# Recommender MLP on eight cores: the last quarter's relu as max(a, -b) + b, and the output in four column tiles

## The chip, the cores and the metric

The kernel runs on the eight cores of one Trainium2 chip. Every core works on its own 512 of the 4096 rows and no core waits for another. The metric is the device time of the slowest core in microseconds. The engines are named as in the profile: PE is TensorE (PEld its weight loads), DVE is VectorE, ACT is ScalarE, POOL is GpSimd and SP is SyncE; a "q" behind a name marks what the engine's sequencer does itself, such as issuing a DMA.

## The reference, cut to what matters

```python
oh = jax.nn.one_hot(z, 48).reshape(4096, 48 * 48)
x = relu(_bn(oh @ w1.T + b1, ...))            # 512 features
x = relu(_bn(x @ w2.T + b2, ...))             # 256 features
for i in range(2):
    r = x
    h = relu(_bn(x @ rw1[i].T + rb1[i], ...))
    h = _bn(h @ rw2[i].T + rb2[i], ...)
    x = relu(h + r)
y = (x @ wout.T + bout).reshape(-1)           # one number per row
```

`_bn` is a batch norm with given mean and variance; the kernel folds it into one scale and one shift per feature (`bn_scale`, `bn_shift`). All of it is float32.

## The kernel before, in words

Features lie on the 128 partitions and the core's 512 rows along the free dimension, so an activation of 256 features is two blocks (m = 0, 1) of 128 x 512. Three stages follow one another on PE. The first (L305 to L309) multiplies one-hot rows by the first layer's weights, 18 chunks of 128, each split in two float32r parts; its operands come in by DMA and are made ready by ACT (`w1_hi`) and DVE (`onehot`, `w1_lo`). The second (L311 to L320) is the dense layers up to the second residual block, each done in two halves of 256 rows so that ACT and DVE can finish one half while PE works on the other. The third is the end of the kernel, and the change is there.

In the end stage the second half of the rows is cut once more into two quarters. `tail_parts` (L166) lists a half and two quarters of 128 rows, each with its own PSUM banks. PE does the last layer for the half with `layer` (L271) and for the two quarters with `layer_by_block` (L283). For each part and each block m, DVE computes `presum`, that is product times scale plus the residual input x (L498, a SCALAR_TENSOR_TENSOR with multiply and add), and ACT computes x = relu(presum + shift) (L395). For the last quarter's block m = 1 it is DVE that does the relu, behind its own presum (L503 to L506), so that the two blocks' relus run beside each other on ACT and DVE.

The output layer has one output feature. `y_product(q, m)` (L289) multiplies one column of `wout` (128 x 1 weights) by one quarter's block of x, and leaves one PSUM row of 128 numbers; m = 0 and m = 1 add up in it. A float32 product appears in the trace as two MATMUL records with a weight load each; they are called passes here. The four rows lie in three PSUM banks (L171): quarter 0 in row 0 and quarter 1 in row `Y_ROW` = 32 of `fc1_ps[2]`, quarter 2 in row 0 of `fc1_ps[3]`, quarter 3 in row 32 of `even_ps[0]`. A row's place decides which columns of PE's array work on it: rows 0 and 32 are two column tiles. PE does quarters 0 and 1 (L330), then quarter 2 (L336), then quarter 3, whose block 0 waits for ACT and whose block 1 waits for DVE's `x_end_ready` (L342 to L345).

DVE adds the bias for quarter 0 (L509) and quarter 3 (L512), ACT for quarters 1 and 2 (L403). Each writes 128 numbers on one partition of `y_row`. SP stores the first three quarters in one DMA (L204), ACT stores the last one on its own DMA queue (L407), and SP waits for both (L206) before the program ends. All loads are issued by SP at the start, in the order of L192 to L200; `bout`, one number, goes to one partition (L199), ahead of the 1.5 MB of the dense weights (L200).

Engines wait on semaphores through `wait_ge`. Where two waits stand ahead of one instruction, the trace has one of them as an EVENT_SEMAPHORE record of its own and the other one inside the instruction.

Of the kernel before, what the change touches and what calls it, by code (L numbers as in the profile page):

```python
# [5 lines left out]
ALU = mybir.AluOpType  # L6
# [6 lines left out]
P = 128  # L13
# [66 lines left out]
def mlp_kernel(nc, z_t, w1_t, dense_t, bn_vectors, wout_t, bout, y):  # L80
    with ExitStack() as ctx:
        def sb(name, shape, dt=F32):
            return ctx.enter_context(nc.sbuf_tensor(name, shape, dt))
# [4 lines left out]
        def sem(name):  # L88
# [12 lines left out]
        bout_sb = sb("bout_sb", [1, 1])  # L101
# [18 lines left out]
        y_row = sb("y_row", [1, TB])  # L120
# [33 lines left out]
        presum_ready = [sem(f"presum{i}_ready") for i in range(BLOCKS)]  # L154
        y_summed = sem("y_summed")
        x_end_ready = sem("x_end_ready")
        y_early_ready = sem("y_early_ready")
        y_late_ready = sem("y_late_ready")
# [12 lines left out]
        y_out = [fc1_ps[2][0:1, quarters[0]], fc1_ps[2][Y_ROW:Y_ROW + 1, quarters[1]],  # L171
                 fc1_ps[3][0:1, quarters[2]],
                 even_ps[0][Y_ROW:Y_ROW + 1, quarters[3]]]
# [6 lines left out]
        def _(sp):  # L180
# [18 lines left out]
            sp.dma_start(bout_sb[:, :], bout).then_inc(bout_in, 16)  # L199
            sp.dma_start(dense_w[:, :, :], dense_t).then_inc(dense_in, 16)  # L200

            sp.wait_ge(y_early_ready, 3)
            early = slice(0, half + quarter)
            sp.dma_start(y[:, early], y_row[:, early]).then_inc(y_stored, 16)  # L204

            sp.wait_ge(y_stored, 16 * 2)  # L206
# [13 lines left out]
        def _(pe):  # L220
# [68 lines left out]
            def y_product(q, m):  # L289
                return nc.tensor.matmul(y_out[q], wout[:, m:m + 1], x[BLOCKS][:, m, quarters[q]],  # L290
                                        start=(m == 0), stop=(m == M2 - 1))
# [38 lines left out]
            for m in range(M2):  # L330

                pe.wait_ge(x_ready[BLOCKS], m + 1)
                for q in (0, 1):
                    last = y_product(q, m)
            last.then_inc(y_summed, 1)
            for m in range(M2):  # L336

                pe.wait_ge(x_ready[BLOCKS], M2 + m + 1)
                last = y_product(2, m)
            last.then_inc(y_summed, 1)  # L340

            pe.wait_ge(x_ready[BLOCKS], 2 * M2 + 1)  # L342
            y_product(3, 0)
            pe.wait_ge(x_end_ready, 1)
            y_product(3, 1).then_inc(y_summed, 1)  # L345

        @block.scalar
        def _(act):
# [31 lines left out]
            for i in range(BLOCKS):  # L380
                for n, (cols, _, odd) in enumerate(parts):
                    for m in range(M2):

                        act.wait_ge(first_summed[i], M2 * n + m + 1)
                        norm_relu(hid[i][:, m, cols], odd[m][:, cols],
                                  bn_res(i, 0) + m).then_inc(hid_ready[i], 1)
                for n, cols in enumerate([part[0] for part in
                                          (parts if i < BLOCKS - 1 else tail_parts)]):
                    for m in range(M2):
                        if i == BLOCKS - 1 and n == len(tail_parts) - 1 and m == M2 - 1:  # L390
                            continue

                        act.wait_ge(presum_ready[i], M2 * n + m + 1)
                        col = bn_res(i, 1) + m
                        nc.scalar.activation(x[i + 1][:, m, cols], presum[i][:, m, cols], ACT.Relu,  # L395
                                             bias=bn_shift[:, col:col + 1]
                                             ).then_inc(x_ready[i + 1], 1)

            act.wait_ge(bout_in, 16)
            for q in (1, 2):  # L400

                act.wait_ge(y_summed, q)
                nc.scalar.activation(y_row[:, quarters[q]], y_out[q], ACT.Identity,  # L403
                                     bias=bout_sb[:, 0:1]).then_inc(y_early_ready, 1)

            act.wait_ge(y_late_ready, 1)
            act.dma_start(y[:, quarters[3]], y_row[:, quarters[3]]).then_inc(y_stored, 16)  # L407

        @block.vector
        def _(dve):  # L410
# [79 lines left out]
            fold_batch_norm()  # L490
            for i in range(BLOCKS):
                for n, (cols, sums) in enumerate([part[:2] for part in
                                                  (parts if i < BLOCKS - 1 else tail_parts)]):
                    for m in range(M2):
# [6 lines left out]
                                                       ).then_inc(presum_ready[i], 1)  # L501

            dve.wait_ge(presum_ready[BLOCKS - 1], len(tail_parts) * M2)  # L503
            nc.vector.tensor_scalar(x[BLOCKS][:, M2 - 1, cols], presum[BLOCKS - 1][:, M2 - 1, cols],
                                    bn_shift[:, col:col + 1], 0.0, ALU.add, ALU.max
                                    ).then_inc(x_end_ready, 1)  # L506
            dve.wait_ge(bout_in, 16)
            dve.wait_ge(y_summed, 1)
            nc.vector.tensor_scalar(y_row[:, quarters[0]], y_out[0], bout_sb[:, 0:1], None,  # L509
                                    ALU.add).then_inc(y_early_ready, 1)  # L510
            dve.wait_ge(y_summed, 3)
            nc.vector.tensor_scalar(y_row[:, quarters[3]], y_out[3], bout_sb[:, 0:1], None,  # L512
                                    ALU.add).then_inc(y_late_ready, 1)
# [47 lines left out]
```

## Time and profile before

| What | us |
|---|---|
| runs of the kernel before, median of 3 | 64.89 (64.88 to 65.72) |
| the profiled execution, its own time | 64.61 |
| its span on the slowest core (core 2) | 62.8 |
| spans of the eight cores | 61.7 to 62.8 |
| end of the last output product on PE | 60.82 |

The span runs from the first to the last instruction of the slowest core; the profiled execution's own time is 1.8 us more, which lies around the span. All times in the rows below count from the start of the span of core 2. A row of a timeline has the start, the duration of the merged group, the engine, the line, the operation with output and inputs by the program's names, and the shapes; in brackets stands how long the engine was idle before it and what ended that. The end of a matmul in the trace is modelled: a pass of 128 columns is shown as 0.27 us, although the next pass may start before it has ended.

### The profile page before, as it was taken

Reading aid. Unit: us, or ns where it says so; the run is one execution under the profiler, and the core shown is the slowest. Engines: PE = TensorE matmul, PEld = TensorE weight load, DVE = VectorE, ACT = ScalarE, POOL = GpSimd, SP = SyncE. Lnnn points to the kernel's source line nnn. Section 1 sums busy time; section 2 is a strip of 40 time slices with the busy share of each in tenths; the row PEclk is TensorE's granted clock in tenths of the full one; section 3 lists DMA queues with packets and bytes.
Section 4 is the critical chain, followed back from the end, with each engine's and each line's share of the span. In section 5 each row is a group of like instructions: output and inputs, shape, how many; then the busy total and the mean of one; then the engine's idle time right before and its main releaser. Section 6 shows DMA issues by size and latency. Waiting matters only on the chain.

```text
span 62.8 us, 769 instructions; the slowest of 8 cores (61.7 to 62.8 us)
## 1 busy us (share of the span) xinstructions
PE 59.9 (95%) x276; PEld 48.0 (76%) x276; DVE 28.3 (45%) x68; ACT 26.1 (42%) x51; POOL 1.0 (2%) x7
## 2 busy tenths in 40 slices
PE   5999989999999999999999999999999999999970
PEld 1348857878888888888888888888888888889940
DVE  3459719579999899977000000000000055003880
ACT  5435044257580686010000456223056644852970
POOL 6000000000000000000000000000000000000000
PEclk9999999999999999999999999999999999999999
DMA  0399899999999995200000000000000000000000
GB/s 0 138 232 137 256 344 240 284 387 331 258 254 373 412 369 250 123 0 10 0 0 0 0 0 0 0 0 0 0 0 10 0 0 0 0 0 0 0 0 1
DMA packets 2041, 6.93 MB, mean 110 GB/s; under 512 B 484, under 2 KB 486, under 8 KB 1910
## 3 DMA queue, kind: packets, MB, share of 16 engines
q1 hardware_dynamic: 2036, 6.89, 36.0%
q8 instruction: 2, 0.03, 0.2%
q14 instruction: 1, 0.01, 0.0%
q10 hardware_dynamic: 2, 0.00, 0.0%
HBM read 6.89 MB, written 0.00 MB: 110 GB/s over the span
## 4 chain that ended last, share of the span: by engine, by line
PE 82%; DMA 10%; SPq 2%; ACT 1%; issue 1%; DVE 1%
PE fc_ps L223 47%; PE fc_ps L271 14%; PE even_ps L271 11%; DMA w_raw<-w_t 10%; PE odd_ps L271 5%; PE odd_ps L283 1%; PE fc_ps L283 1%; PE fc_ps L290 1%; SPq L184 1%; ACT w_hi L360 1%; SPq L192 1%; DVE y_row L512 1%; PE even_ps L290 1%
## 5 line engine op out<-in xcount | busy, mean ns | idle before, releaser
L223 PE MATMUL fc_ps<-onehot,w_hi 128*128 128x512 f32 x72 | 22.1, 402 | 0.2 <-ACT w_hi L360 0.2
L223 PE MATMUL fc_ps<-onehot,w_lo 128*128 128x512 f32 x72 | 21.4, 392 | 0.0
L223 PEld LDWEIGHTS fc_ps<-onehot,w_hi 128*128 128x128 f32 x72 | 13.5, 191 | 3.9 <-issue 0.8
L223 PEld LDWEIGHTS fc_ps<-onehot,w_lo 128*128 128x128 f32 x72 | 13.6, 190 | 3.2 <-DVE w_lo L435 0.2
L435 DVE TENSOR_TENSOR w_lo<-w_raw,w_hi 128x512 fp32r<-128x512 f32 (+1 forms) x21 | 12.6, 611 | 3.5 <-ACT w_hi L360 2.2
L498 DVE SCALAR_TENSOR_TENSOR presum<-even_ps,bn_scale,x 128x256 f32<-128x256 f32 x4 | 1.8, 484 | 25.2 <-PE even_ps L271 25.2
L364 ACT ACTIVATE w_hi<-w_raw 128x512 fp32r<-128x512 f32 x15 | 8.5, 623 | 6.6 <-DMA w_raw<-w_t 6.6
L350 ACT ACTIVATE h<-fc_ps,bn_shift,bn_scale 128x512 f32<-128x512 f32 x4 | 3.1, 780 | 8.9 <-PE fc_ps L223 8.9
L427 DVE TENSOR_SCALAR onehot<-z_wide,cats 128x512 fp32r<-128x512 int32 x12 | 5.8, 482 | 0.0
L395 ACT ACTIVATE x<-presum,bn_shift 128x256 f32<-128x256 f32 (+1 forms) x9 | 3.9, 471 | 3.3 <-DVE presum L498 3.2
L360 ACT ACTIVATE w_hi<-w_raw 128x256 fp32r<-128x256 f32 x6 | 2.1, 408 | 5.1 <-DMA w_raw<-w_t 5.1
L271 PE MATMUL odd_ps<-x,dense_w 128*128 128x256 f32 x16 | 3.8, 379 | 0.0
L271 PE MATMUL fc_ps<-x,dense_w 128*128 128x256 f32 x16 | 3.8, 379 | 0.0
L271 PE MATMUL even_ps<-hid,dense_w 128*128 128x256 f32 x16 | 3.8, 379 | 0.0
L427 DVE TENSOR_SCALAR onehot<-even_ps,cats 128x512 fp32r<-128x512 f32 x5 | 3.7, 745 | 0.0
L271 PE MATMUL fc_ps<-h,dense_w 128*128 128x256 f32 x16 | 3.6, 379 | 0.0
L271 PE MATMUL even_ps<-h,dense_w 128*128 128x256 f32 x16 | 3.6, 379 | 0.0
L271 PEld LDWEIGHTS even_ps<-h,dense_w 128*128 128x128 f32 x16 | 3.0, 190 | 0.4
L271 PEld LDWEIGHTS odd_ps<-x,dense_w 128*128 128x128 f32 x16 | 3.0, 190 | 0.4
L271 PEld LDWEIGHTS fc_ps<-h,dense_w 128*128 128x128 f32 x16 | 3.0, 190 | 0.4
L271 PEld LDWEIGHTS fc_ps<-x,dense_w 128*128 128x128 f32 x16 | 3.0, 190 | 0.4
L271 PEld LDWEIGHTS even_ps<-hid,dense_w 128*128 128x128 f32 x16 | 3.0, 190 | 0.4
(54 smaller groups left out, 33.7 us busy)
## 6 DMA issues: line engine op xcount, KB each, us to landing
w_raw<-w_t SPq DMA_DIRECT2D x4, 768.0 KB, 13.4
dense_w<-dense_t SPq DMA_DIRECT2D x1, 1536.0 KB, 18.6
w_raw<-w_t SPq DMA_DIRECT2D x4, 256.0 KB, 4.9
w_raw<-w_t SPq DMA_DIRECT2D x1, 512.0 KB, 9.2
z_wide<-z_t SPq DMA_DIRECT2D x2, 256.0 KB
vectors<-bn_vectors SPq DMA_DIRECT2D x1, 35.0 KB, 15.7
z_rows<-z_t SPq DMA_DIRECT2D x1, 32.0 KB, 1.7
wout<-wout_t SPq DMA_DIRECT2D x1, 1.0 KB, 15.3
```

Source lines behind the costliest of these rows:

```text
L184: sp.dma_start(w1_raw[:, chunks, :], w1_t[rows, :].rearrange("(p c) h -> p c h", c=W1_LOADS[i])).then_inc(w1_in[i], 16)
L223: return nc.tensor.matmul(fc1_ps[m][:, :], w[:, k, cols], onehot[:, k % SLOTS, :], start=first, stop=last)
L271: last = nc.tensor.matmul(out_ps[m][:, cols], dense_w[:, w_chunk + k, m * P:(m + 1) * P], src[:, k, cols], start=(k == 0), stop=(k == k_ch ...
L283: last = nc.tensor.matmul(out_ps[m][:, cols], dense_w[:, w_chunk + k, m * P:(m + 1) * P], src[:, k, cols], start=(k == 0), stop=(k == k_ch ...
L290: return nc.tensor.matmul(y_out[q], wout[:, m:m + 1], x[BLOCKS][:, m, quarters[q]], start=(m == 0), stop=(m == M2 - 1))
L350: return nc.scalar.activation(out, sums, ACT.Relu, bias=bn_shift[:, col:col + 1], scale=bn_scale[:, col:col + 1])
L360: nc.scalar.activation(w1_hi[:, k, cols], w1_raw[:, k, cols], ACT.Copy).then_inc(w1_hi_ready, 1)
L364: nc.scalar.activation(w1_hi[:, k, :], w1_raw[:, k, :], ACT.Copy).then_inc(w1_hi_ready, 1)
L395: nc.scalar.activation(x[i + 1][:, m, cols], presum[i][:, m, cols], ACT.Relu, bias=bn_shift[:, col:col + 1]).then_inc(x_ready[i + 1], 1)
L427: nc.vector.tensor_scalar(onehot[:, k % SLOTS, :], indices, cats[:, cg:cg + 1], None, ALU.is_equal).then_inc(onehot_ready, 1)
L435: nc.vector.tensor_tensor(w1_lo[:, k, cols], w1_raw[:, k, cols], w1_hi[:, k, cols].bitcast(F32), ALU.subtract).then_inc(w1_lo_ready, 1)
L498: nc.vector.scalar_tensor_tensor(presum[i][:, m, cols], sums[m][:, cols], bn_scale[:, col:col + 1], x[i][:, m, cols], ALU.mult, ALU.add).t ...
```

## The change

The last quarter is no longer relu(a + b) with a = product times scale and b = x + shift, but max(a, -b) + b, which is the same number. `minus_x` = -(x + shift) is made by DVE while it waits in the second block. At the end DVE computes `clipped` = max(product times scale, minus_x) straight from PSUM, in one SCALAR_TENSOR_TENSOR for each block, and PE adds up wout times clipped and -wout times minus_x; so b is multiplied apart, with `minus_wout`, which DVE makes once. The relus of the last quarter on ACT and DVE go.

The four output rows lie in rows 0, 32, 64 and 96 of one bank, four column tiles. PE does the three finished quarters and the minus product for each block, then the two products of `clipped`. One DVE instruction adds the bias for all four rows at once, on all 128 partitions (those between are not used), and one DMA of SP stores four rows of 128 numbers. `bout` is therefore loaded to 128 partitions. ACT does neither a bias nor a store any more.

```diff
@@ -98,7 +98,8 @@
         cats = sb("cats", [P, CGROUPS])
         vectors = sb("vectors", [P, 5, BN_COLS])
         wout = sb("wout", [P, M2])
-        bout_sb = sb("bout_sb", [1, 1])
+        minus_wout = sb("minus_wout", [P, M2])
+        bout_sb = sb("bout_sb", [P, 1])
         bn_scale = sb("bn_scale", [P, BN_COLS])
         bn_shift = sb("bn_shift", [P, BN_COLS])
         bn_tmp = sb("bn_tmp", [P, 4, BN_COLS])
@@ -117,7 +118,9 @@
         x = [sb(f"x{i}", [P, M2, TB]) for i in range(BLOCKS + 1)]
         hid = [sb(f"hid{i}", [P, M2, TB]) for i in range(BLOCKS)]
         presum = [sb(f"presum{i}", [P, M2, TB]) for i in range(BLOCKS)]
-        y_row = sb("y_row", [1, TB])
+        minus_x = sb("minus_x", [P, M2, quarter])
+        clipped = sb("clipped", [P, M2, quarter])
+        y_rows = sb("y_rows", [P, quarter])
 
         fc1_ps = [psum(f"fc1_ps{m}") for m in range(M1)]
         even_ps = [psum(f"even_ps{m}") for m in range(M2)]
@@ -152,10 +155,11 @@
         hid_ready = [sem(f"hid{i}_ready") for i in range(BLOCKS)]
         second_summed = [sem(f"second_summed{i}") for i in range(BLOCKS)]
         presum_ready = [sem(f"presum{i}_ready") for i in range(BLOCKS)]
+        minus_wout_ready = sem("minus_wout_ready")
+        minus_x_ready = sem("minus_x_ready")
+        clipped_ready = sem("clipped_ready")
         y_summed = sem("y_summed")
-        x_end_ready = sem("x_end_ready")
-        y_early_ready = sem("y_early_ready")
-        y_late_ready = sem("y_late_ready")
+        y_ready = sem("y_ready")
         y_stored = sem("y_stored")
 
 
@@ -168,9 +172,7 @@
         quarters = [slice(i * quarter, (i + 1) * quarter) for i in range(4)]
 
 
-        y_out = [fc1_ps[2][0:1, quarters[0]], fc1_ps[2][Y_ROW:Y_ROW + 1, quarters[1]],
-                 fc1_ps[3][0:1, quarters[2]],
-                 even_ps[0][Y_ROW:Y_ROW + 1, quarters[3]]]
+        y_ps = fc1_ps[2]
 
         z_ps = even_ps[0]
 
@@ -196,14 +198,15 @@
                     load_z_wide(1 + Z_WIDE_BEHIND.index(i))
             sp.dma_start(vectors[:, :, :], bn_vectors).then_inc(vectors_in, 16)
             sp.dma_start(wout[:, :], wout_t).then_inc(wout_in, 16)
-            sp.dma_start(bout_sb[:, :], bout).then_inc(bout_in, 16)
+            sp.dma_start(bout_sb[:, :], bout.partition_broadcast(P)).then_inc(bout_in, 16)
             sp.dma_start(dense_w[:, :, :], dense_t).then_inc(dense_in, 16)
 
-            sp.wait_ge(y_early_ready, 3)
-            early = slice(0, half + quarter)
-            sp.dma_start(y[:, early], y_row[:, early]).then_inc(y_stored, 16)
-
-            sp.wait_ge(y_stored, 16 * 2)
+            sp.wait_ge(y_ready, 1)
+            sp.dma_start(y.rearrange("o (q c) -> (o q) c", q=4),
+                         y_rows[0:3 * Y_ROW + 1:Y_ROW, :]
+                         ).then_inc(y_stored, 16)
+
+            sp.wait_ge(y_stored, 16)
 
         @block.gpsimd
         def _(pool):
@@ -286,9 +289,9 @@
                                                 stop=(k == k_chunks - 1))
                     last.then_inc(summed, 1)
 
-            def y_product(q, m):
-                return nc.tensor.matmul(y_out[q], wout[:, m:m + 1], x[BLOCKS][:, m, quarters[q]],
-                                        start=(m == 0), stop=(m == M2 - 1))
+            def y_product(q, weights, rows, m, first=False, last=False):
+                return nc.tensor.matmul(y_ps[q * Y_ROW:q * Y_ROW + 1, :quarter],
+                                        weights[:, m:m + 1], rows, start=first, stop=last)
 
             one_w = nc.const_aps.tensor(1.0, [P, P], BF16)
             one_rows = nc.const_aps.tensor(1.0, [P, TB], BF16)
@@ -327,22 +330,19 @@
                                second_summed[end])
 
             pe.wait_ge(wout_in, 16)
+            pe.wait_ge(minus_wout_ready, 1)
+            pe.wait_ge(minus_x_ready, M2)
             for m in range(M2):
 
-                pe.wait_ge(x_ready[BLOCKS], m + 1)
-                for q in (0, 1):
-                    last = y_product(q, m)
+                pe.wait_ge(x_ready[BLOCKS], M2 + m + 1)
+                for q in range(3):
+                    y_product(q, wout, x[BLOCKS][:, m, quarters[q]], m, m == 0, m == M2 - 1)
+                y_product(3, minus_wout, minus_x[:, m, :], m, first=(m == 0))
+            for m in range(M2):
+
+                pe.wait_ge(clipped_ready, m + 1)
+                last = y_product(3, wout, clipped[:, m, :], m, last=(m == M2 - 1))
             last.then_inc(y_summed, 1)
-            for m in range(M2):
-
-                pe.wait_ge(x_ready[BLOCKS], M2 + m + 1)
-                last = y_product(2, m)
-            last.then_inc(y_summed, 1)
-
-            pe.wait_ge(x_ready[BLOCKS], 2 * M2 + 1)
-            y_product(3, 0)
-            pe.wait_ge(x_end_ready, 1)
-            y_product(3, 1).then_inc(y_summed, 1)
 
         @block.scalar
         def _(act):
@@ -385,26 +385,14 @@
                         norm_relu(hid[i][:, m, cols], odd[m][:, cols],
                                   bn_res(i, 0) + m).then_inc(hid_ready[i], 1)
                 for n, cols in enumerate([part[0] for part in
-                                          (parts if i < BLOCKS - 1 else tail_parts)]):
+                                          (parts if i < BLOCKS - 1 else tail_parts[:-1])]):
                     for m in range(M2):
-                        if i == BLOCKS - 1 and n == len(tail_parts) - 1 and m == M2 - 1:
-                            continue
 
                         act.wait_ge(presum_ready[i], M2 * n + m + 1)
                         col = bn_res(i, 1) + m
                         nc.scalar.activation(x[i + 1][:, m, cols], presum[i][:, m, cols], ACT.Relu,
                                              bias=bn_shift[:, col:col + 1]
                                              ).then_inc(x_ready[i + 1], 1)
-
-            act.wait_ge(bout_in, 16)
-            for q in (1, 2):
-
-                act.wait_ge(y_summed, q)
-                nc.scalar.activation(y_row[:, quarters[q]], y_out[q], ACT.Identity,
-                                     bias=bout_sb[:, 0:1]).then_inc(y_early_ready, 1)
-
-            act.wait_ge(y_late_ready, 1)
-            act.dma_start(y[:, quarters[3]], y_row[:, quarters[3]]).then_inc(y_stored, 16)
 
         @block.vector
         def _(dve):
@@ -488,9 +476,12 @@
                 make_onehot(k)
                 split_lo(k, slice(0, HD1), w1_in[LOAD_OF_CHUNK[k]], pieces_through(k))
             fold_batch_norm()
+            dve.wait_ge(wout_in, 16)
+            nc.vector.tensor_scalar(minus_wout[:, :], wout[:, :], -1.0, None,
+                                    ALU.mult).then_inc(minus_wout_ready, 1)
             for i in range(BLOCKS):
                 for n, (cols, sums) in enumerate([part[:2] for part in
-                                                  (parts if i < BLOCKS - 1 else tail_parts)]):
+                                                  (parts if i < BLOCKS - 1 else tail_parts[:-1])]):
                     for m in range(M2):
 
                         dve.wait_ge(second_summed[i], M2 * n + m + 1)
@@ -499,18 +490,29 @@
                                                        bn_scale[:, col:col + 1], x[i][:, m, cols],
                                                        ALU.mult, ALU.add
                                                        ).then_inc(presum_ready[i], 1)
-
-            dve.wait_ge(presum_ready[BLOCKS - 1], len(tail_parts) * M2)
-            nc.vector.tensor_scalar(x[BLOCKS][:, M2 - 1, cols], presum[BLOCKS - 1][:, M2 - 1, cols],
-                                    bn_shift[:, col:col + 1], 0.0, ALU.add, ALU.max
-                                    ).then_inc(x_end_ready, 1)
+                if i == BLOCKS - 2:
+
+                    for m in range(M2):
+                        dve.wait_ge(x_ready[BLOCKS - 1], M2 + m + 1)
+                        col = bn_res(BLOCKS - 1, 1) + m
+                        nc.vector.tensor_scalar(minus_x[:, m, :], x[BLOCKS - 1][:, m, quarters[3]],
+                                                bn_shift[:, col:col + 1], -1.0, ALU.add, ALU.mult
+                                                ).then_inc(minus_x_ready, 1)
+
+
+            dve.wait_ge(minus_x_ready, M2)
+            cols, sums = tail_parts[-1]
+            for m in range(M2):
+
+                dve.wait_ge(second_summed[BLOCKS - 1], M2 * (len(tail_parts) - 1) + m + 1)
+                col = bn_res(BLOCKS - 1, 1) + m
+                nc.vector.scalar_tensor_tensor(clipped[:, m, :], sums[m][:, cols],
+                                               bn_scale[:, col:col + 1], minus_x[:, m, :],
+                                               ALU.mult, ALU.max).then_inc(clipped_ready, 1)
             dve.wait_ge(bout_in, 16)
             dve.wait_ge(y_summed, 1)
-            nc.vector.tensor_scalar(y_row[:, quarters[0]], y_out[0], bout_sb[:, 0:1], None,
-                                    ALU.add).then_inc(y_early_ready, 1)
-            dve.wait_ge(y_summed, 3)
-            nc.vector.tensor_scalar(y_row[:, quarters[3]], y_out[3], bout_sb[:, 0:1], None,
-                                    ALU.add).then_inc(y_late_ready, 1)
+            nc.vector.tensor_scalar(y_rows[:, :], y_ps[:, :quarter], bout_sb[:, 0:1], None,
+                                    ALU.add).then_inc(y_ready, 1)
 
 
 def kernel(**inputs):
```

## Rows read from the trace of the kernel before

**Rows 1.** The page: share of each engine over the span, and the granted clock.
```profile
PE 59.9 (95%) x276; PEld 48.0 (76%) x276; DVE 28.3 (45%) x68; ACT 26.1 (42%) x51; POOL 1.0 (2%) x7
...
PEclk9999999999999999999999999999999999999999
```

**Rows 2.** The chain that ended last, from 40 us on: start, us, what.
```profile
57.89 0.89 PE fc_ps L283 x8
58.78 0.89 PE odd_ps L283 x8
59.67 0.64 PE fc_ps L290 x9
...
60.64 0.20 PE even_ps L290 x2
60.83 0.03 issue
60.86 0.34 DVE y_row L512
```

**Rows 3.** The timeline of the last stage, DVE, ACT and the stores.
```profile
59.26 0.80 DVE L498 SCALAR_TENSOR_TENSOR presum<-odd_ps,bn_scale,x 128x128 f32<-128x128 f32 x2
60.10 0.29 DVE L504 TENSOR_SCALAR x<-presum,bn_shift 128x128 f32<-128x128 f32 x1
60.31 0.74 ACT L403 ACTIVATE y_row<-fc_ps,bout_sb 1x128 f32<-1x128 f32 x2 [0.26 <-PE fc_ps L290]
60.44 0.38 PE L290 MATMUL even_ps<-x,wout 128*1 128x128 f32 x2
60.86 0.34 DVE L512 TENSOR_SCALAR y_row<-even_ps,bout_sb 1x128 f32<-1x128 f32 x1 [0.19 <-PE even_ps L290]
61.08 0.26 SPq L204 DMA_DIRECT2D y<-y_row  x1
61.23 0.49 ACTq L407 DMA_DIRECT2D y<-y_row  x1
```

**Rows 4.** What SP's queue waited for: line, releaser, us, times, longest.
```profile
SPq L81 <- DMA y<-y_row: 1.1, 1, 1.1
```

**Rows 5.** Timeline of short stretches at 59.2 to 60.2 us: ACT's and DVE's last pieces.
```profile
59.20 0.40 ACT L395 ACTIVATE x<-presum,bn_shift 128x128 f32<-128x128 f32 x1
59.26 0.35 DVE L498 SCALAR_TENSOR_TENSOR presum<-odd_ps,bn_scale,x 128x128 f32<-128x128 f32 x1
59.65 0.40 ACT L395 ACTIVATE x<-presum,bn_shift 128x128 f32<-128x128 f32 x1
59.71 0.35 DVE L498 SCALAR_TENSOR_TENSOR presum<-odd_ps,bn_scale,x 128x128 f32<-128x128 f32 x1
```

**Rows 6.** Timeline of short stretches at 59.6 to 60.2 us: PE's output passes.
```profile
59.40 0.28 PE L283 MATMUL odd_ps<-hid,dense_w 128*128 128x128 f32 x1
59.60 0.28 PE L290 MATMUL fc_ps<-x,wout 128*1 128x128 f32 x2
59.60 0.39 PE L290 MATMUL fc_ps<-x,wout 128*1 128x128 f32 x4
59.82 0.39 PE L290 MATMUL fc_ps<-x,wout 128*1 128x128 f32 x4
```

**Rows 7.** Line L290 by itself: duration ns min/median/max, first and last start.
```profile
L290 PE MATMUL fc_ps<-x,wout x12: 270/272/273, 59.6 to 60.4; 128*1 128x128 f32 x12
L290 PE MATMUL even_ps<-x,wout x4: 270/270/271, 60.1 to 60.5; 128*1 128x128 f32 x4
```

**Rows 8.** Single lines of DVE by themselves, same columns as rows 7.
```profile
L427 DVE TENSOR_SCALAR onehot<-even_ps,cats x5: 742/745/747, 5.4 to 13.6; 128x512 fp32r<-128x512 f32 x5
L463 DVE TENSOR_TENSOR bn_shift<-bn_tmp,vectors x1: 175/175/175, 29.5 to 29.5; 128x14 f32<-128x14 f32 x1
L498 DVE SCALAR_TENSOR_TENSOR presum<-even_ps,bn_scale,x x4: 483/484/484, 50.6 to 57.9; 128x256 f32<-128x256 f32 x4
```

**Rows 9.** Timeline of 52 to 58 us: DVE and ACT in the second block.
```profile
52.83 0.94 ACT L395 ACTIVATE x<-presum,bn_shift 128x256 f32<-128x256 f32 x2 [0.79 <-DVE presum L498]
57.50 0.92 DVE L498 SCALAR_TENSOR_TENSOR presum<-even_ps,bn_scale,x 128x256 f32<-128x256 f32 x2 [4.27 <-PE even_ps L271]
```

**Rows 10.** Timeline of SP: the issues of the small loads and of z_rows.
```profile
0.74 0.37 SPq L192 DMA_DIRECT2D z_rows<-z_t  x1
7.96 0.68 SPq L198 DMA_DIRECT2D wout<-wout_t  x1
8.67 0.29 SPq L199 DMA_DIRECT2D bout_sb<-bout  x1
9.01 0.41 SPq L200 DMA_DIRECT2D dense_w<-dense_t  x1
```

**Rows 11.** The page: DMA issues, KB each, us from issue to landing.
```profile
dense_w<-dense_t SPq DMA_DIRECT2D x1, 1536.0 KB, 18.6
z_rows<-z_t SPq DMA_DIRECT2D x1, 32.0 KB, 1.7
wout<-wout_t SPq DMA_DIRECT2D x1, 1.0 KB, 15.3
```

**Rows 12.** Line L271 by itself: the first reading of the dense weights.
```profile
L271 PEld LDWEIGHTS even_ps<-h,dense_w x16: 188/190/190, 38.5 to 41.8; 128*128 128x128 f32 x16
```

**Rows 13.** Lines L402 and L332 by themselves: waits that stand as their own records.
```profile
L402 ACTq EVENT_SEMAPHORE  x1: 17/17/17, 60.3 to 60.3; - x1
...
L332 PEldq EVENT_SEMAPHORE  x1: 51/51/51, 58.6 to 58.6; - x1
```

## The prediction

> **What bounds the kernel now.** I read the page first: PE is busy for 95% of the span and the granted clock stays in the highest digit, the 2.4 GHz level, in all 40 slices [rows 1]. So nothing can be won for PE by waking it. The chain that ended last comes next: it stays on PE through L283 and L290 and leaves it only at 60.83 for the bias of the last quarter on DVE [rows 2]. The change touches nothing that this chain passes before 59.6, so the question is the last 3.2 us. There the timeline shows one serial path [rows 3, 5]: DVE's two presums end at 60.06 (59.71 + 0.35), the relu of L504 runs from 60.10 to 60.39, PE's two last passes from 60.44 to 60.82, L512 from 60.86 to 61.20, ACT's store is issued at 61.23, and SP sees it land 1.1 us after the end of its own issue (61.08 + 0.26 + 1.1 = 62.4) [rows 3, 4]. The span ends 0.4 us later. From ACT's issue to the landing that is 1.17 us.
>
> **The relu goes; what is late next.** The two `clipped` have the form and shape of the presums they replace (one PSUM and one SBUF input, 128x128), so they too take 0.35 each and end at 59.61 and 60.06 [rows 5]. L504 with its two hand-overs disappears: before, the last product could start at 60.44; now its operand is seen by PE at 60.11 (60.06 plus the 0.05 from 60.39 to 60.44 in [rows 3]). By that alone 0.33 would be won. But the product of `clipped` does not stand alone: it adds up in the same PSUM row, so in the same column tile, behind the two minus products. That tile has four products, eight passes, one after the other. How long is a pass? The one row with a single product shows two records of 0.27 in 0.38, so its second pass starts 0.11 after the first [rows 3, 7]. The pairs say the same: four passes in 0.39 from 59.60 and four more from 59.82 [rows 6], a step of 0.11 for each two (0.109 by the starts 59.60 and 59.82, two steps apart). When does the tile start? L290 begins at 59.60, when the passes of L283 (the last at 59.40) are through [rows 6]; the new waits do not move that, since the x of quarter 2's block 0 is done by about 59.25 and block 1 by 59.60 (59.20 + 0.40) [rows 5], and block 1 is needed only two steps after the start. Three products are sent off ahead of the fourth, 0.01 each at most [rows 6], so tile 3 starts at 59.62. Its eighth pass begins 7 steps of 0.109 later, at 60.38, and is shown as ended at 60.65 (0.27, [rows 7]) instead of 60.82. Gain: 0.17, not 0.33. The other 0.16 is the tile's queue, which is late next.
>
> This needs four column tiles at work together; the trace has two. Two passes that start within 0.01 of one another and then again every 0.11 [rows 6] are two products, since the passes of one product are a step apart. Bounds: four at full pace (60.65), or only two at a time (16 passes in eight steps, then four alone: the last begins 11 steps after 59.60, at 60.80, and ends at 61.07, 0.42 later). I take the first, as the second tile cost nothing in these rows: 0.109 a step beside 0.109 alone.
>
> The rows above show passes of different tiles side by side. Against it speaks the Trainium skill, "TensorE: Matmul & The Clock Gate", section "Part 3: Packing small matmuls", under "What overlaps and what doesn't": matmuls start and end strictly in program order. By that rule a product's second pass would hold up the next product's first, so each product would cost a step, the last pass would begin 12 steps after 59.60, at 60.91, and the kernel would be slower; this is a rival below. The trace disagrees with it so far: in program order the second record of the first product stands ahead of the first record of the second product, yet two tiles start together.
>
> **One bias for four rows.** It replaces L512 and has the same input, a PSUM row of 128 numbers a partition, but on 128 partitions: the presums from PSUM take 484 ns for 256 elements and 351 for 128 [rows 5, 8], so an element costs 1.04 ns; the onehot from PSUM, 128x512, takes 745 ns [rows 8], less 384 elements 0.35, and L512's 1x128 takes 0.34 [rows 3]. Partitions cost nothing. The wait does: L512 had only one wait and started 0.04 after the product's end. Now `bout_in` and `y_summed` stand ahead of the instruction, as they do ahead of ACT's first bias, where the wait is a record of its own [rows 13] and the start is 0.10 after the product's end (59.82 + 0.39 = 60.21 to 60.31) [rows 3, 6]. DVE thus starts about 0.11 behind, at 60.76, and ends at 61.10. Cost: 0.07; bounds 0 and 0.07. The biases of L509 and L403, and ACT's relu at 59.65, lay beside PE's work and give nothing back.
>
> **One store of four rows.** SP issues 0.03 after the bias, as before, at 61.13. The trace has no store of four rows. Nearest is ACT's store, one row of 512 B, 1.17 to landing; far on the other side z_rows, 16 rows of 2 KB, a load, 1.7 [rows 11]. SP's issue is shorter than ACT's (0.26 against 0.49, [rows 3]; z_rows has 0.37, [rows 10]), so the lower bound is 0.23 less than ACT's, 0.94. I take 1.22, ACT's time plus a tenth of the way to z_rows: four rows and 2 KB are much nearer to the one row. Landing at 62.35 against 62.40.
>
> How the four rows are shared out no row shows. The Trainium skill, "DMA: Bandwidth & Descriptors", section "Why a DMA increments its semaphore by 16 and not by 1", says that a DMA uses the largest number of engines up to 16 that divides its slowest dimension, so here four engines with a row each, where one row uses one engine. By that rule the rows go side by side and the store stays at the lower part of my bounds; no run here shows it.
>
> **What is hidden.** The load of `bout` becomes 128 small pieces like wout's, so its issue may take 0.68 instead of 0.29 [rows 10]. Only the dense weights are queued behind it on SP: they land at 27.6 (9.01 + 18.6, [rows 10, 11]), 28.0 then, and are first read at 38.5 [rows 12]; 10 us of cover. `minus_wout` costs DVE about 0.18, like the small instruction of L463, at 29.7, and DVE has nothing to do until 50.6 [rows 8]; wout is there since 23.3 [rows 10, 11]. `minus_x` is two TENSOR_SCALARs of L504's shape, 0.29 each [rows 3], behind ACT's x at 53.77; they end near 54.1, inside DVE's idle 4.27 before 57.50 [rows 9]. Without that cover, 0.58 would fall on the presums.
>
> **The sum.** Against the profiled execution: PE -0.17, the wait +0.07, the store +0.05: -0.05. Span 62.8 to 62.75, own time 64.61 to 64.56. The median of the runs shown is 64.89, 0.28 above that execution, so I predict 64.84, rounded to 64.8. A measurement of this kernel tells about 2%, 1.3 us, from no change, and the whole tail after PE's last layer is 3.2: a difference of 2% has no place to come from.
>
> **The rivals.**
> First, the other side: four column tiles don't run together. At two at a time PE ends at 61.07, 0.25 after the 60.82 of now, and with +0.07 and +0.05 the kernel takes 65.3; strictly in order the last pass begins at 60.91, ends at 61.18, and it takes 65.4. It decides as soon as the minus product's last pass ends after 60.65 or so. For it: never more than two at once in the trace. Against it: two cost no more than one. 0.15 (of it 0.03 strictly in order).
> Second, the store: four rows land as late as z_rows, 1.7. That is 0.48 more than I take, 65.3. For it: the last of four rows must be confirmed, not one. Against it: z_rows moves 32 KB, sixteen times as much. 0.12.
> Third, PE is held up in sending off: its sequencer stands at the wait for quarter 2 until about 59.3, where now it passes its last separate wait, L332, at 58.6 [rows 13] and gets 1.0 ahead of PE's array; ten products must follow. If each took a step of 0.11 to send off, the tenth would be sent near 60.4 and end at 60.8 (0.11 and 0.27 more), which is 0.15 over my time: 65.0. Two products starting within 0.01 [rows 6] speak against it, though they may have been sent ahead. 0.07.
> Fourth, the queue of tile 3 doesn't bind, and the last product starts at 60.11: another 0.16 won, 64.7. It would need the minus products to begin before L283 is through. 0.07.
> Something at the start or around the span that I don't see, either way: 0.05. My forecast: 0.54, its own range 64.6 to 65.1.
>
> **How the numbers follow.** The range 64.3 to 65.4 takes in the store's lower bound (0.28 less than I take, 64.56) with the fourth rival (64.4), and the first three at their full price. Faster by over 2% 0.02, slower by over 2% 0.04 (the first two together are 65.7, 1.3%), within 2% 0.94.
>
> **What would show it.** Right: no TENSOR_SCALAR between the second `clipped` and the bias; twenty passes of L290's successor, four starts within 0.03 at 59.6, eight in tile 3 with steps of 0.11 and no pause before the clipped ones; the last ended near 60.65, the bias at 60.76, one store at 61.13, landing near 62.35. Wrong: starts in pairs, or a last pass after 60.5; a landing over 1.4 after the issue; a presum or a first dense product that starts later than now.

## The result and the profile after

The changed kernel takes 65.83 us, median of 6 runs (65.58 to 66.07), against 65.31 for the kernel before, median of 6 in the same comparison. The ratio is 1.012 [1.007, 1.016]: slower by about 1.2%, where the prediction said 0.05 us faster. Ratios, their 95% intervals and mean spans over several runs leave out disturbed runs, which lie over 1.5% above their kernel's fastest; medians are over all runs. The profiled execution took 65.72 with a span of 63.9 (before: 64.61 and 62.8, so 1.1 more in both).

The page of the changed kernel has the shares of the engines and of the chain that ended last.

```profile
PE 60.0 (94%) x280; PEld 47.3 (74%) x280; DVE 28.6 (45%) x69; ACT 25.1 (39%) x48; POOL 1.0 (2%) x7
...
PE 69%; DMA 19%; SPq 5%; ACT 1%; issue 1%; DVE 1%; DVEq 0%
```

PE does four passes more than in [rows 1] and is as busy. The chain has DMA at 19% (10% before): this core waited longer for the first layer's weights than the core shown before. Such waits differ from core to core, between 0.1 and 1.4 us on most, in every kernel here, the one before included, so the stages are compared in other views.

The end of the chain of the changed kernel, from PE's last layer on, answers to [rows 2]: start, us, what.

```profile
58.66 0.89 PE fc_ps L286 x8
59.55 0.89 PE odd_ps L286 x8
60.44 1.00 PE fc_ps L293 x20
61.44 0.03 issue
61.47 0.02 DVEq L513
61.49 0.05 issue
61.54 0.35 DVE y_rows L514
```

The timeline of its last stage answers to [rows 3, 5, 6]:

```profile
60.10 0.73 DVE L509 SCALAR_TENSOR_TENSOR clipped<-odd_ps,bn_scale,minus_x 128x128 f32<-128x128 f32 x2 [0.16 <-PE odd_ps L286]
60.37 0.28 PE L293 MATMUL fc_ps<-x,wout 128*1 128x128 f32 x3
60.39 0.27 PE L293 MATMUL fc_ps<-minus_x,minus_wout 128*1 128x128 f32 x1
60.48 0.28 PE L293 MATMUL fc_ps<-x,wout 128*1 128x128 f32 x3
60.50 0.27 PE L293 MATMUL fc_ps<-minus_x,minus_wout 128*1 128x128 f32 x1
...
60.72 0.27 PE L293 MATMUL fc_ps<-minus_x,minus_wout 128*1 128x128 f32 x1
60.83 0.60 PE L293 MATMUL fc_ps<-clipped,wout 128*1 128x128 f32 x4
61.54 0.35 DVE L514 TENSOR_SCALAR y_rows<-fc_ps,bout_sb 128x128 f32<-128x128 f32 x1 [0.70 <-PE fc_ps L293]
61.92 0.59 SPq L205 DMA_DIRECT2D y<-y_rows  x1
```

The serial path has the shape that was predicted. Four products start within 0.02 and again 0.11 later, tile 3 runs on in steps of 0.11 (60.39, 60.50, ..., 60.72, 60.83) without a pause ahead of the clipped ones, and the last pass ends at 61.43, 1.06 after the first one's start, where it was 1.22 before. The bias starts 0.11 later, behind one wait that is a record of its own (DVEq L513). Then SP issues for 0.59, and its queue's wait for the landing (answers to [rows 4]) is:

```profile
SPq L81 <- DMA y<-y_rows: 1.0, 1, 1.0
```

So the store lands at 63.5; by the records of its landing that is 1.62 after the start of its issue, where 1.22 was predicted.

The other difference stands at the front, where nothing had been looked for. The first and the last of the first layer's last 24 passes, 23 steps apart, before and after, from the timelines of PE:

```profile
33.24 0.39 PE L223 MATMUL fc_ps<-onehot,w_hi 128*128 128x512 f32 x1
...
38.50 0.39 PE L223 MATMUL fc_ps<-onehot,w_lo 128*128 128x512 f32 x1
```

```profile
33.90 0.40 PE L226 MATMUL fc_ps<-onehot,w_hi 128*128 128x512 f32 x1
...
39.27 0.39 PE L226 MATMUL fc_ps<-onehot,w_lo 128*128 128x512 f32 x1
```

Here PE waits for nothing, and yet 23 steps take 5.37 instead of 5.26. Worked out over the second half of the layer on all eight cores, a step takes 233.3 ns instead of 228.9. The layer has 144 passes, so 143 x 4.4 ns = 0.63 us. The granted clock is 1.000 on all eight cores in both, so the clock is not the reason. The page's mean duration of one pass hides the change: over both kinds it is 397 ns in both kernels (399 and 395 after, 402 and 392 before), as the mean holds a few long passes early in the layer, one of 763 ns before. The median rises from 392 to 394; the starts show the whole.

The change by stages, as means over the eight cores of the profiled executions. The tail is counted from the start of the last pass of PE's last layer to the end of the span.

| | before | after |
|---|---|---|
| first layer, one step, ns | 228.9 | 233.3 |
| first layer's last pass to last layer's last pass, us | 20.9 | 20.9 |
| tail on PE, to the end of the last output pass, us | 1.42 | 1.26 |
| tail behind PE, us | 2.00 | 2.52 |

That is 0.63 + 0.36 = 1.0 us, or 1.5%, inside the interval, and over several runs the mean span of a core rose by as much, from 62.4 (the kernel before, run beside e1 to e3) to 63.4. Between the two profiled executions it rose by 1.36 (62.18 to 63.54). The other 0.4 is waiting for operands inside the first layer, which takes 33.19 from its first to its last start before and 34.22 after. That part isn't put down to the change: e8 below, with the same loads as the changed kernel and the old step, takes 33.20.

### The profile page after: what moved, and what is told of

The parts are those of the page before. It is cut to its first block, busy times and chain, and to the rows that moved or that the text cites. A ratio compares the mean times of both kernels' runs of the same rounds, so it can differ in the third digit from the quotient of the medians.

```text
span 63.9 us, 775 instructions; the slowest of 8 cores (62.8 to 63.9 us)
## 1 busy us (share of the span) xinstructions
PE 60.0 (94%) x280; PEld 47.3 (74%) x280; DVE 28.6 (45%) x69; ACT 25.1 (39%) x48; POOL 1.0 (2%) x7
## 4 chain that ended last, share of the span: by engine, by line
PE 69%; DMA 19%; SPq 5%; ACT 1%; issue 1%; DVE 1%; DVEq 0%
PE fc_ps L226 35%; DMA w_raw<-w_t 19%; PE fc_ps L274 14%; PE even_ps L274 11%; PE odd_ps L274 5%; SPq L186 3%; PE fc_ps L293 2%; PE odd_ps L286 1%; PE fc_ps L286 1%; SPq L191 1%; ACT w_hi L364 1%; SPq L194 1%; DVE y_rows L514 1%; DVEq L513 0%
```

## The experiments

### Why the first layer's step grew

No line of the first layer is changed. What is changed is where its operands lie. In the built programs tiles lie in the order of their declaration, each in slots of 32 bytes on a partition. `minus_wout` has 8 bytes and takes a slot; it stands behind `wout`, ahead of `onehot`, while the weights `w1_hi` and `w1_lo` stand ahead of both. Added up from the declared sizes, `onehot` begins 94816 bytes behind the start of `w1_hi` instead of 94784. The theory was that the place of `onehot` sets the step, at first as a multiple of 64 bytes. The rival was that the new work elsewhere (the broadcast of `bout`, `minus_wout`, one more wait) slows the layer.

e1 moves the small tile behind everything that the first layer reads; e2 leaves it and adds a second one; e3 is the kernel before with such a tile and no other change.

```diff
 # e1_moved_back
-        minus_wout = sb("minus_wout", [P, M2])   # behind wout
+        minus_wout = sb("minus_wout", [P, M2])   # behind y_rows
 # e2_second_pad: the changed kernel
         minus_wout = sb("minus_wout", [P, M2])
+        pad = sb("pad", [P, M2])
 # e3_before_pushed: the kernel before
         wout = sb("wout", [P, M2])
+        pad = sb("pad", [P, M2])
```

> The changed kernel with minus_wout allocated last, so that every tile behind wout lies where it lay before (onehot at a multiple of 64 bytes again). Theory (address): the step of a pass of the first layer falls from 233.6 to 228.8 ns, 144 steps, 0.70 us; the tail (from the start of the last pass of the last layer to the end of the span, 3.78 us) stays; about 65.1 us. Rival (loads): the first layer was late because the loads came late, by chance or through the 128 pieces of bout; then the step stays at 233.6 and the time near 65.8.

> The changed kernel with one more unused tensor of 8 bytes behind minus_wout, so that the tiles behind it lie 64 bytes further than before instead of 32. If onehot's place within 64 bytes decides: step 228.8 ns, tail 3.78, about 65.1 us. If any shift of the tiles costs the same, or minus_wout itself does: 233.6 ns, 65.8 us.

> The kernel before with one unused tensor of 8 bytes behind wout and nothing else. Address: the step rises from 228.8 to 233.6 ns, so 0.70 us more, about 65.6 us, tail 3.42 as before. Rival (loads, or anything else in the change): no difference from the kernel before.

The same two passes in the timelines of e1 and of e3:

```profile
34.02 0.39 PE L226 MATMUL fc_ps<-onehot,w_hi 128*128 128x512 f32 x1
...
39.29 0.39 PE L226 MATMUL fc_ps<-onehot,w_lo 128*128 128x512 f32 x1
```

```profile
35.19 0.39 PE L224 MATMUL fc_ps<-onehot,w_hi 128*128 128x512 f32 x1
...
40.55 0.40 PE L224 MATMUL fc_ps<-onehot,w_lo 128*128 128x512 f32 x1
```

e1 has the old step (5.27 for 23; 228.9 ns on the eight cores) with all of the change's work in it, and e3 the new one (5.36; 233.3 ns) with none of it. That settles it between theory and rival. On the core with the fewest waits the whole layer shows it too: 32.84 us before, 32.83 in e1, 33.44 in e3. e3 also takes the time: 65.49, median of 10, ratio 1.007 [1.003, 1.011] to the kernel before, where 143 steps are worth 1.0%; the mean span of a core rises by 0.62. Its tail is that of before (3.42).

e1's time does not fit as well. By the account it should lie 0.36 us above the kernel before, 0.55%; measured were 65.78, median of 4, ratio 1.014 [1.008, 1.020]. Only three runs stand behind that ratio. The mean span of a core rises by 0.51 in them, nearer to 0.36, and the slowest core's by 0.86, so much of the excess lies in single late cores. e8 below, the same kernel with one wait moved, took 65.02 in one run. Why e1's slowest cores were late stays open, and its times alone don't show the first layer's gain; its step and its tail do, as expected.

e2 refutes the multiple of 64: with `onehot` 64 bytes further, the step was 232.5 ns on six cores and 233.4 on two. (Its four runs lie between 65.30 and 68.53, and its time isn't used.)

e9 moves the weights together with `onehot`, by 64 bytes each, in the kernel before; e10 moves `onehot` alone by 192.

```diff
 # e9_all_pushed: the kernel before, ahead of w1_raw
+        pad = sb("pad", [P, 16])
 # e10_before_192: the kernel before, ahead of onehot
+        pad = sb("pad", [P, 48])
```

> The kernel before with 64 bytes of padding ahead of w1_raw, so that the weights and onehot both lie 64 bytes further and their distance is as it was. If the distance between the two operands that PE reads decides the step: 228.9 ns. If onehot's own address does: 232.5 to 233.4, as in e2.

> The kernel before with 192 bytes of padding ahead of onehot and nothing else. Step 226.7 ns as in e7, 0.32 us less than before in the first layer, tail 3.42: ratio about 0.995. If the place costs something elsewhere, the 20.9 us from the first layer's end to the last layer's end grow.

The same passes in e9, and in e7 (below), which has `onehot` moved by 192 bytes too:

```profile
33.40 0.39 PE L224 MATMUL fc_ps<-onehot,w_hi 128*128 128x512 f32 x1
...
38.66 0.39 PE L224 MATMUL fc_ps<-onehot,w_lo 128*128 128x512 f32 x1
```

```profile
34.85 0.39 PE L226 MATMUL fc_ps<-onehot,w_hi 128*128 128x512 f32 x1
...
40.06 0.39 PE L226 MATMUL fc_ps<-onehot,w_lo 128*128 128x512 f32 x1
```

Moved together by 64 bytes nothing changes (5.26; 228.9 ns; one run of 64.76), where `onehot` alone, moved as far, takes the step to 232.5 (e2). So it is the distance between the two operands of a pass that counts, not the place of either. All kernels by that distance, `onehot` less `w1_hi` (or `w1_lo`, which gives the same), modulo 256:

| distance mod 256 | step, ns | kernels |
|---|---|---|
| 0 | 226.7 | e7, e10, e11 (+192), e12 (+448) |
| 64 | 228.9 | before, e1, e8, e9 |
| 96 | 233.3 | after, e3, e4 |
| 128 | 232.5 (233.4 on two cores) | e2 |
| 160 | 234.3 | e6 |
| 192 | 233.3 | e5 |

That the step comes back after 256 bytes rests on +192 and +448 alone, and other distances were not tried. The stretch from the first layer's last pass to the last layer's last pass stayed at 20.89 to 20.90 us on the mean in all these kernels.

e10's gain of 143 x 2.2 ns = 0.31 us is too small to be measured: median 65.15 of 11 runs against 65.14, ratio 0.998 [0.993, 1.002].

### Why the store took 1.62

Three theories: each row costs (then two rows lie between one and four); the bytes or pieces cost (then sixteen rows cost more than four); or the step between the rows' partitions costs. All four kernels have `minus_wout` at the end, and pads of 32, 128, 96 and 192 bytes ahead of `onehot`, from which they stand in the table above. Each ran once, and its output isn't that of the reference: e4 stores one row and e5 two; e6 and e7 store neighbouring partitions, whose numbers are not the output.

```diff
-            sp.dma_start(y.rearrange("o (q c) -> (o q) c", q=4), y_rows[0:3 * Y_ROW + 1:Y_ROW, :])
 # e4_one_row
+            sp.dma_start(y[:, quarters[3]], y_rows[3 * Y_ROW:3 * Y_ROW + 1, :])
 # e5_two_rows
+            sp.dma_start(y[:, half:].rearrange("o (q c) -> (o q) c", q=2),
+                         y_rows[2 * Y_ROW:3 * Y_ROW + 1:Y_ROW, :])
 # e6_four_neighbours
+            sp.dma_start(y.rearrange("o (q c) -> (o q) c", q=4), y_rows[0:4, :])
 # e7_sixteen_rows
+            sp.dma_start(y.rearrange("o (q c) -> (o q) c", q=16), y_rows[0:16, 0:32])
```

> e1 with a store of one row alone (quarter 3; the other three quarters are left out of the output) and with 32 bytes of padding directly ahead of onehot, so that onehot moves and the small tiles and z_wide don't. The two parts are read apart, the store in the tail, the place of onehot in the first layer's step. Store, if four rows cost the time: first packet 0.6 us after the issue as in the kernel before, landing 1.15, tail 3.30. If the queue of SP or its second turn costs it: 1.6, tail 3.78. Place: 233.3 ns if it is onehot's own address that counts, 228.9 if it is that of another tile behind wout.

> e1 with a store of two rows (quarters 2 and 3; the others are left out) and onehot 128 bytes further. Store, if it grows with the rows: between one row and four, landing near 1.3. If every store of more than one row takes the same way: 1.6. Place: a period of 128 bytes or less gives 228.9 ns; if not, another step, as with 64 bytes (232.5 to 233.4).

> e1 with a store of four rows that lie on partitions 0 to 3 instead of 0, 32, 64 and 96 (three of the quarters then hold what does not belong there), and onehot 96 bytes further. Store: 1.6 if the number of rows counts, less if the step of 32 partitions does. Place: open; another step than 228.9 if only certain distances are good.

> e1 with the same 2 KB stored from 16 partitions of 128 bytes each (the output then holds what does not belong there), and onehot 192 bytes further, which is a multiple of 128 bytes from w1_hi. Store: if the cost grows with the rows, over 1.65 to landing; if it belongs to the number four, near z_rows's 1.7 or less. Place: open; 228.9 ns or less if the step depends on the distance to the weights.

Two rows 32 partitions apart (e5) and four neighbours (e6), the issue in the timeline of SP:

```profile
62.49 0.57 SPq L206 DMA_DIRECT2D y<-y_rows  x1
```

```profile
62.39 0.30 SPq L206 DMA_DIRECT2D y<-y_rows  x1
```

Over the eight cores, from the start of the issue:

| store | issue, ns | first packet, us | landing, us |
|---|---|---|---|
| one row (e4) | 273 | 0.74 to 0.80 | 1.10 to 1.16 |
| four rows on neighbouring partitions (e6) | 297 | 0.77 to 0.80 | 1.19 to 1.20 |
| sixteen short rows on neighbours (e7) | 355 | 0.80 to 0.86 | 1.35 to 1.37 |
| two rows 32 partitions apart (e5) | 570 | 1.21 to 1.23 | 1.57 to 1.61 |
| four rows 32 partitions apart (after) | 588 | 1.22 to 1.23 | 1.62 to 1.65 |

Half as many rows with the step cost as much as four with it, and four rows without it cost 0.43 less. So it is the step of the partitions, not the number of rows, which adds 0.02 to 0.09 core by core (from one row to four neighbours, and from two rows to four with the step). e4's one row lies on partition 96, so that place by itself costs nothing. Steps other than 1 and 32 were not tried. All of the 0.43 goes before the first packet, and 0.29 of it is SP's issue itself (588 less 297). What the hardware does there no run shows. (e4's expectation took 0.6 to the first packet from the kernel before; that packet, 0.59 to 0.65 after ACT's issue, belongs to SP's other store, and ACT's own comes at 0.73 to 0.80. The whole times of these four runs, 65.8 to 67.1 beside one run of 65.81 of the kernel before, are set by what single cores lost at the start and say nothing on the store.)

### The wait ahead of the bias

e8 is e1 with the wait for `bout` moved up to where DVE waits for `wout`, so that the bias has one wait left.

```diff
+            dve.wait_ge(bout_in, 16)
             dve.wait_ge(wout_in, 16)
...
-            dve.wait_ge(bout_in, 16)
             dve.wait_ge(y_summed, 1)
```

> e1 with DVE's wait for bout moved ahead of minus_wout, so that the bias has one wait alone. Prediction's term: the bias starts 0.04 us after the last product instead of 0.11, the tail is 0.07 shorter, 3.71. Rival: the distance is that of a PSUM read of 128 partitions and stays at 0.11.

```profile
60.21 0.60 PE L293 MATMUL fc_ps<-clipped,wout 128*1 128x128 f32 x4
60.85 0.35 DVE L514 TENSOR_SCALAR y_rows<-fc_ps,bout_sb 128x128 f32<-128x128 f32 x1 [0.63 <-PE fc_ps L293]
```

In this timeline of e8 the last pass ends at 60.81 and the bias starts at 60.85, 0.04 later instead of 0.11. The tail is 0.07 shorter than e1's (3.705 against 3.776).

### A version from what was learned

e11 keeps the changed product, with `minus_wout` at the end, 192 bytes ahead of `onehot`, the early wait, `bout` on one partition again, and stores from a single partition: ACT and DVE add the biases, ACT stores quarters 0 to 2 and SP the last one. e12 is the same with 448 bytes.

```diff
-            sp.dma_start(y.rearrange("o (q c) -> (o q) c", q=4), y_rows[0:3 * Y_ROW + 1:Y_ROW, :])
+            sp.dma_start(y[:, quarters[3]], y_row[:, quarters[3]])
...
+            act.dma_start(y[:, early], y_row[:, early])
```

> The changed product (max(a, -b), b apart, four column tiles) with the stores of the kernel before: each quarter biased by itself, three stored by ACT, the last by SP in one row; minus_wout last in memory, the wait for bout early, 192 bytes ahead of onehot. Step 226.7 (-0.32 us), PE's tail 1.26 instead of 1.42, bias 0.04 after the product, one-row store 1.15: tail 3.23. Together 0.5 us less than before, ratio 0.992. If ACT's early store becomes the last to land, the tail is up to 0.1 longer.

> e11 with 448 instead of 192 bytes ahead of onehot. If the step depends on the place modulo 256 bytes: 226.7 ns again. If not, another step. Tail as in e11.

e11 takes 64.89, median of 12, against 65.14 (23 runs): ratio 0.996 [0.992, 1.000], not clearly faster; the mean span of a core falls from 62.54 to 62.23. Its step is 226.7 and its tail 3.36, a little under before's 3.42, but not the 3.23 that was expected. The timeline of e11's end shows why:

```profile
60.55 0.60 PE L295 MATMUL even_ps<-clipped,wout 128*1 128x128 f32 x4
60.73 0.74 ACT L402 ACTIVATE y_row<-fc_ps,bout_sb 1x128 f32<-1x128 f32 x2 [0.63 <-PE fc_ps L295]
60.81 0.34 DVE L526 TENSOR_SCALAR y_row<-fc_ps,bout_sb 1x128 f32<-1x128 f32 x1 [0.26 <-PE fc_ps L295]
61.19 0.35 DVE L529 TENSOR_SCALAR y_row<-even_ps,bout_sb 1x128 f32<-1x128 f32 x1
61.50 0.49 ACTq L407 DMA_DIRECT2D y<-y_row  x1
61.57 0.27 SPq L209 DMA_DIRECT2D y<-y_row  x1
```

PE and DVE do what was expected: the last bias starts 0.04 behind the last pass (61.15 to 61.19). But the early store is no longer early. The three finished quarters come out of PE together, ACT's two biases run until 61.47, and its store is issued 0.07 ahead of SP's. One store has landed at 62.645 and the other at 62.83. Each store's data packet has a closing packet of 4 bytes behind it. ACT's goes first, so the first landing is taken for ACT's: 1.13 to 1.20 after its issue over the eight cores. SP's then comes 1.25 to 1.29 after its issue, where the single row in e4 took 1.10 to 1.16 with no other store beside it. SP's packet is as early as there (0.74 to 0.80); the 0.13 to 0.16 is lost behind it. The kernel before, also with two stores in flight, has the same gap: its landings are 0.16 to 0.18 apart with closing packets 0.10 to 0.12 apart, those of e11 and e12 0.16 to 0.19 with closing packets 0.03 to 0.04 apart. So with both stores in flight the second landing kept this distance from the first however close the packets were; why, no run shows. e12 has e11's step and tail (226.7; 3.36); its one run, 66.18, had two late cores (64.4 and 64.2, the others 61.8 to 62.7).

## Why the prediction was wrong

**The step that failed first** is "The change touches nothing that this chain passes before 59.6". It was read off the instructions of the diff. But the chain passes the first layer, and the diff's new tile moves that layer's `onehot` by 32 bytes against its weights: 0.63 us, shown by e1 (the slower step is gone without the move) and e3 (it is there with the move alone). From this step followed "a difference of 2% has no place to come from", which looked for places in the last 3.2 us only; for the start and what lies around the span the prediction left a chance of 0.05, with no cause named.

**The second** is the term "I take 1.22" for the store; it measured 1.62. For four rows on neighbouring partitions the size was right: e6 has 1.20. What was missing is that the rows lie 32 partitions apart, 0.43 more. The second rival named 1.7 and 65.3; its price came out nearly whole (0.40 of 0.48), its reason (four confirmations) didn't, since two rows cost the same as four, and four neighbours took 1.20.

**What held.** PE's gain was 0.17 and measured 0.16. The column tile's queue is what binds: the second clipped operand is there at 60.83, when the tile still works at the first. Four tiles run at full pace (a step of 0.11 for all four, as for two before), so the first and the third rival fall, and with no pause ahead of the clipped products the fourth too. On the rule of strict program order in the Trainium skill, "TensorE: Matmul & The Clock Gate", section "Part 3: Packing small matmuls", the changed kernel's trace disagrees more plainly than before: all four first passes start between 60.37 and 60.39, ahead of all four second ones (60.48 to 60.50). The weight loads come product by product: both of the first product (60.372 and 60.375) stand ahead of the second product's first (60.379), so its second pass is the earlier one in the program. The wait cost 0.07, as said (e8). The bias takes 0.35 on 128 partitions, where it took 0.34 on one.

The rule of the Trainium skill, "DMA: Bandwidth & Descriptors", section "Why a DMA increments its semaphore by 16 and not by 1", agrees with the trace as far as it shows: the store went as four packets of 512 B that start within 0.06 us of one another and overlap, and the semaphore of its landing rose four times behind them; e4's one row went as one packet, with one such rise. Which engines carried them the trace doesn't name. What the prediction drew from the rule, that the store stays in the lower part of its bounds (0.94 to 1.7), failed: the time went before the first packet.

What was to be hidden is hidden. `minus_x` and the issue of `bout`, in the changed kernel's lines and timeline of SP:

```profile
L498 DVE TENSOR_SCALAR minus_x<-x,bn_shift x2: 285/286/286, 54.1 to 54.6; 128x128 f32<-128x128 f32 x2
```

```profile
9.84 0.51 SPq L201 DMA_DIRECT2D bout_sb<-bout  x1
10.40 0.59 SPq L202 DMA_DIRECT2D dense_w<-dense_t  x1
```

The pieces were sized from rows at 0.29 and 0.68 and took 0.29 and 0.51.

The sum by the measured terms: first layer +0.63, PE -0.16, the wait +0.07, the store +0.45 (1.62 against 1.17), which is +1.0, as the table of the stages has it. The whole times agree with it only roughly: the ratio of 1.012 is 0.8 us, and the medians differ by 0.52, as that of the kernel before is 65.31 over the 6 runs of the comparison and was 64.89 over the 3 that the prediction starts from.

## What to carry to other kernels

A diff changes more than its instructions: a tile of 8 bytes that stands in the middle moves all behind it, so put small new tiles last, and compare the steps between starts in stages that the diff doesn't touch. For a store, ask on which partitions the rows lie, before how many there are. A single run's waits for loads can be larger than the effect sought, so the account was made in stages, over all cores, and not from whole times.

## What was not expected of the hardware

The step of a float32r pass of 512 columns lies between 226.7 and 234.3 ns by the distance of its two operands in a partition, modulo 256 bytes, with the granted clock at the 2.4 GHz level in all of these. The Trainium skill, "TensorE: Matmul & The Clock Gate", section "Step-by-step: what each phase is for", says that loading the next weights takes no reading from the running matmul, as PE reads the two operands through separate ports; e2 and e9 show that here the step isn't independent of where the two operands lie to each other; whether it is the reading that is slower, no run shows. Not every pass does it: the dense layers' float32 passes of 256 columns kept a mean step of 215.75 to 215.86 ns in all fourteen kernels, although `h1`, `x` and `hid` lie behind `onehot` and moved with it against `dense_w`.

A store from partitions 32 apart costs 0.43 us more than one from neighbours: four rows landed after 1.62 to 1.65 and two after 1.57 to 1.61, beside 1.19 to 1.20 for four neighbours.
